# First attention: keys turned by VectorE and transfers instead of TensorE

### Which function is being tuned?

```python
def rmsnorm(x, g, eps=EPS):
    var = jnp.mean(jnp.square(x), axis=-1, keepdims=True)
    return x * jax.lax.rsqrt(var + eps) * g

def _L0_xattn_ref(hidden_states, encoder_hidden_states, Wq, Wk, Wv, Wo, gq, gk):
    q = (hidden_states @ Wq).reshape(B, Sq, H, D)
    k = (encoder_hidden_states @ Wk).reshape(B, Skv, H, D)
    v = (encoder_hidden_states @ Wv).reshape(B, Skv, H, D)
    q = rmsnorm(q, gq)
    k = rmsnorm(k, gk)
    scores = jnp.einsum('bqhd,bkhd->bhqk', q, k) * scale
    attn = jax.nn.softmax(scores, axis=-1)
    out = jnp.einsum('bhqk,bkhd->bqhd', attn, v)
    return out.reshape(B, Sq, H * D) @ Wo

x = x + jnp.tanh(g_xattn[0]) * _L0_xattn_ref(_layernorm(x), ctx_1024, ...)
x = x + jnp.tanh(g_ffn[0]) * _L0_ffn_ref(_layernorm(x), ...)
x = x + jnp.tanh(g_xattn[1]) * _L1_xattn_ref(_layernorm(x), ctx_1024, ...)
x = x + jnp.tanh(g_ffn[1]) * _L1_ffn_ref(_layernorm(x), ...)
```

### Which lines change?

- Keys: instead of four TensorE transpositions (KT) and a scaled copy out of PSUM on ScalarE (KTc), VectorE transposes 32x32 blocks of the scaled keys (TK), and transfers put the blocks in their places. The score matmul reads the keys straight from where the transfers land.
- Swaps: queries, keys and probabilities go from SBUF to SBUF in four transfers per pair of units, with no copy in DRAM. The head dimension and the keys' positions come out in another order, which the gains and a second, reordered load of the context follow.
- The copy of the keys out of PSUM (Kc) goes from VectorE to ScalarE; the squares are taken from PSUM.
- The product of the negated maximum with the queries' root (NB, 128x4) goes from VectorE to GpSimd.
- The lead-in begins with one key unit instead of four, the loop at -7 instead of -8, and the output lag is 7 instead of 8. VT and VO use the output banks, the first X and CT other banks. The context's split (CN) is made in two halves. From unit 60 the copy of the turned queries goes to VectorE.
- Key buffers are 4 instead of 5, probability buffers 3 instead of 4, squares 1 instead of 2.

```diff
-KEYS = 5
+KEYS = 4
+PROBS = 3
+LATE = 60
+FIRST_LAG = 7
...
+    opening = "LNA0 CT0 CT1 WK0 K0 WQ0 LNB0 X0 X1 Kq0 Kc0 Kr0"
+    lead = {-7: "VT0 WK1", -6: "VT1 WQ1 GN0", -5: "VT2", -4: "VT3", -2: "WQ2 WK2", 1: "CN0", 2: "CN1 WK3", 3: "WQ3", 10: "GT0"}
+    products = {-3: "VO0 VO1", -2: "VO2", -1: "VO3", 0: "VO4", 1: "VO5", 2: "VO6", 3: "VO7"}
+    norm = {2: "LA0", 3: "LA1", 4: "LA2", 5: "LA3 LM0", 6: "LB0 LB1", 7: "LB2 CT0", 8: "LB3 CT1"}
...
-        unit(v + 7, "TQ")
+    for v in range(-7, U + FIRST_LAG):
+        s = v + 2 - FIRST_LAG
+        unit(v + 6, "TQ")
+        unit(v + 5, "TK")
         unit(v, "R", "Rp")
         if v < U:
             unit(v - 1, "TV")
-        unit(v + 3, "KT")
+        unit(v + 2, "S")
+        if v + 3 < LATE:
+            unit(v + 3, "Qc")
+        unit(s + 1, "Th")
+        unit(v + 6, "Qq")
+        if 0 <= v < U - H and v % H == 9:
+            words("X0 X1", v // H + 1)
+        words(products.get(v, ""))
+        unit(s, "C")
         unit(v + 2, "Sm")
-        unit(v + 7, "Qq")
-        if 0 <= v < U - H and v % H == 8:
-            words("X0 X1", v // H + 1)
-        unit(v + 4, "KH")
-        unit(s, "C")
         unit(s + 1, "Tl")
-        if v + 7 > 3:
-            unit(v + 7, "K")
-        unit(v + 3, "KTc")
-        if v + 6 > 3:
-            unit(v + 6, "Kr")
-        unit(v + 7, "Qr")
-        unit(v + 5, "RT")
         unit(s, "Ch", "Cl")
+        if v + 3 >= LATE:
+            unit(v + 3, "Qc")
+        unit(v + 2, "NB")
+        unit(v + 7, "K", "Kq", "Kc", first=1)
         unit(s - 1, "W")
+        unit(v + 6, "Qr")
+        unit(v + 5, "RT", first=-1)
+        unit(v + 6, "KH")
+        unit(v + 7, "Kr", first=1)
         if s > 1 and s % H in (1, 15):
             words("E0" if s % H == 15 else "E1", s // H - (s % H == 1))
         unit(v + 1, "EX")
-        if v + 7 > 3:
-            unit(v + 7, "Kc", "Kq")
-        if 0 <= s < U - H and s % H == 15:
-            words("CN0", s // H + 1)
-        unit(v + 8, "Q")
+        if 0 <= s < U - H and s % H in (13, 15):
+            words("CN0" if s % H == 13 else "CN1", s // H + 1)
+        unit(v + 7, "Q")
...
+        k_turned = sb("k_turned", [P, 2, 4, 2, N // 4])
-        kt = sb("kt", [P, 2, QH * P])
+        k_blocks = sb("k_blocks", [P, 2, 4, 2, N // 4])
-        staged = [nc.dram_tensor(f"staged_{n}0", (2, P, 2 * N), F32, kind="Internal").ap() for n in ("p", "q")]
...
-            def send(p, made, source, via, sent, landed):
+            def outputs_of(t):
+                own = slice(t * QH, (t + 1) * QH)
+                sp.dma_start(w["o_raw"][:, own, :], a["L0_xattn_Wo"].rearrange("(h d) e -> d h e", d=P)[:, own, :]).then_inc(sem(f"wo_loaded{t}"), 16)
+
+            def swap(p, made, source, target, landed, free):
                 s = p % 2
                 sp.wait_ge(sem(made), 2 * p + 2)
                 if p >= 2:
-                    sp.wait_ge(sem(f"{landed}{s}"), 64 * (p // 2))
-                sp.dma_start(via[s], source[:, s, :, :, :].rearrange("p j u x -> p (j u x)")).then_inc(sem(sent), 16)
-
-            def fetch(p, via, sent, target, landed, free):
-                s = p % 2
-                if p >= 2:
                     sp.wait_ge(sem(free), 2 * p - 2)
-                sp.wait_ge(sem(sent), 16 * (p + 1))
-                rows = via[s].rearrange("(i r) (j x) -> j r i x", i=4, j=4)
-                for j in range(4):
-                    sp.dma_start(target[32 * j:32 * j + 32, s, :, :, :].rearrange("p i u x -> p i (u x)"), rows[j]).then_inc(sem(f"{landed}{s}"), 16)
-
+                for i in range(4):
+                    sp.dma_start(target[:, s, i, :, :].rearrange("p u x -> p (u x)"),
+                                 source[32 * i:32 * i + 32, s, :, :, :].rearrange("p j u x -> p j (u x)")).then_inc(sem(f"{landed}{s}"), 16)
+
...
+            for v in range(-5, U + 1):
+                if v % 2:
+                    if (v + 5) // 2 < U // 2:
+                        swap((v + 5) // 2, "q_blocks_made", q_blocks, q_turned, "q_landed", "q_copied")
+                else:
+                    if (v + 4) // 2 < U // 2:
+                        swap((v + 4) // 2, "k_blocks_made", k_blocks, k_turned, "k_landed", "s_filled")
+                    if v >= 2:
+                        swap((v - 2) // 2, "blocks_made", blocks, turned, "landed", "pt_ready")
...
-                elif name == "KT":
-                    pe.wait_ge(sem("kh_ready"), n + 1)
-                    for h in range(QH):
-                        last = nc.tensor.transpose(bank[:, h * P:(h + 1) * P], k_raw[:, n % KEYS, h * P:(h + 1) * P], core.ident[:, :])
                 elif name == "S":
-                    pe.wait_ge(sem("q_copied"), n + 1)
-                    pe.wait_ge(sem("kt_copied"), n + 1)
+                    if n < LATE:
+                        pe.wait_ge(sem("q_copied"), n + 1)
+                    else:
+                        pe.wait_ge(sem("q_copied_late"), n - LATE + 1)
+                    pe.wait_ge(sem(f"k_landed{n // 2 % 2}"), 64 * (n // 4 + 1))
                     if n >= 2:
                         pe.wait_ge(sem("exp_done"), n - 1)
                     for h in range(QH):
-                        last = nc.tensor.matmul(s_bank[n % 2][:, h * P:(h + 1) * P], q[:, n % 2, h, :], kt[:, n % 2, h * P:(h + 1) * P], start=True, stop=True)
+                        last = nc.tensor.matmul(s_bank[n % 2][:, h * P:(h + 1) * P], q[:, n % 2, h, :], k_turned[:, n // 2 % 2, :, n % 2, 32 * h:32 * h + 32],
+                                                start=True, stop=True)
...
                 elif name == "Kq":
-                    act.wait_ge(sem("k_copied"), n + 1)
-                    if n >= 2:
-                        act.wait_ge(sem("k_summed"), n - 1)
-                    nc.scalar.activation(k_sq[:, n % 2, :, 0:P], k_raw[:, n % KEYS, :].rearrange("p (h d) -> p h d", d=P), ACT.Square).then_inc(sem("k_squared"), 1)
-                elif name == "KTc":
+                    act.wait_ge(filled["K"], n + 1)
+                    if n >= 1:
+                        act.wait_ge(sem("k_summed"), n)
+                    nc.scalar.activation(k_sq[:, :, 0:P], bank[:, :].rearrange("p (h d) -> p h d", d=P), ACT.Square).then_inc(sem("k_squared"), 1)
+                elif name == "Kc":
+                    if n >= KEYS:
+                        act.wait_ge(sem("k_blocks_made"), n - KEYS + 1)
+                    nc.scalar.activation(k_raw[:, n % KEYS, :], bank[:, :], ACT.Copy).then_inc(sem("k_copied"), 1)
+                elif name == "Qc" and n < LATE:
                     if n == 0:
                         act.wait_ge(sem("gain_made"), 1)
-                    act.wait_ge(filled["KT"], n + 1)
-                    if n >= 2:
-                        act.wait_ge(sem("s_filled"), n - 1)
-                    nc.scalar.activation(kt[:, n % 2, :], bank[:, :], ACT.Copy, scale=w["gain"][:, 0:1]).then_inc(sem("kt_copied"), 1)
-                elif name == "Qc":
                     act.wait_ge(sem(f"q_landed{n // 2 % 2}"), 64 * (n // 4 + 1))
                     if n >= 2:
                         act.wait_ge(sem("s_filled"), n - 1)
                     nc.scalar.activation(by_block(q[:, n % 2, :, :]), q_turned[:, n // 2 % 2, :, n % 2, :].rearrange("p i (h t) -> p i h t", h=QH),
-                                         ACT.Copy).then_inc(sem("q_copied"), 1)
+                                         ACT.Copy, scale=w["gain"][:, 0:1]).then_inc(sem("q_copied"), 1)
...
-                elif name == "Kc":
-                    dve.wait_ge(filled["K"], n + 1)
-                    if n >= KEYS:
-                        dve.wait_ge(filled["KT"], n - KEYS + 1)
-                    nc.vector.tensor_copy(k_raw[:, n % KEYS, :], bank[:, :]).then_inc(sem("k_copied"), 1)
-                elif name in ("Kr", "Qr"):
-                    kind, squares, low = (1, k_sq, "k") if name == "Kr" else (0, q_sq, "q")
+                elif name == "TK":
+                    dve.wait_ge(sem("kh_ready"), n + 1)
+                    if n % 2 == 0 and p >= 2:
+                        dve.wait_ge(sem(f"k_landed{p % 2}"), 64 * (p // 2))
+                    nc.vector.transpose(by_quarter(k_blocks[:, p % 2, :, n % 2, :]),
+                                        k_raw[:, n % KEYS, :].rearrange("p (h j s) -> p h j s", h=QH, j=4)).then_inc(sem("k_blocks_made"), 1)
+                elif name == "Qc" and n >= LATE:
+                    dve.wait_ge(sem(f"q_landed{n // 2 % 2}"), 64 * (n // 4 + 1))
+                    dve.wait_ge(sem("s_filled"), n - 1)
+                    nc.vector.tensor_scalar(by_block(q[:, n % 2, :, :]), q_turned[:, n // 2 % 2, :, n % 2, :].rearrange("p i (h t) -> p i h t", h=QH),
+                                            w["gain"][:, 0:1], None, ALU.mult).then_inc(sem("q_copied_late"), 1)
...
                 elif name == "Sm":
                     dve.wait_ge(sem("s_filled"), n + 1)
+                    if n >= 2:
```

(116 more changed lines are left out.)

86 lines of the change are left out of this document (45 added, 41 removed).

### Where does the old version spend its time?

One profiled execution on the slowest core, in us unless ns is written; L12 is line 12 of the kernel. 1 busy time (PEld: TensorE's weight loads), 2 busy tenths in 40 slices (PEclk: granted clock), 3 DMA queues, 4 the chain that ended last, 5 costly groups with the idle time before them and its releaser, 6 DMA issues. The chain is left out here.

```text
span 1263.4 us, 23097 instructions
## 1 busy us (share of the span) xinstructions
PE 1183.2 (94%) x7395; PEld 1049.8 (83%) x7395; DVE 892.8 (71%) x2372; ACT 734.9 (58%) x2053; POOL 623.4 (49%) x592
## 2 busy tenths in 40 slices
PE   5778998998998799999999989999999998999998
PEld 3557897997997688888888888898998988888987
DVE  5578998998999666643433346667687777788858
ACT  3568997887888644332222257666566653556642
POOL 2467886886887743100000002866668776223430
PEclk8889999999999999999999999999999998999999
DMA  5445654555557420796100002434344356413435
GB/s 198 160 165 161 200 191 152 190 189 164 189 186 196 153 52 1 219 326 180 46 0 1 1 18 67 141 111 134 101 127 142 109 176 201 117 51 108 129 98 179
DMA packets 135028, 168.34 MB, mean 133 GB/s; under 512 B 22297, under 2 KB 114978, under 8 KB 134530
## 3 DMA queue, kind: packets, MB, share of 16 engines
q1 hardware_dynamic: 131506, 157.58, 40.0%
q0 software_dynamic: 3408, 9.34, 2.0%
HBM read 87.15 MB, written 79.73 MB: 132 GB/s over the span
## 5 line engine op out<-in xcount | busy, mean ns | idle before, releaser
L1583 ACT ACTIVATE act_g_f<-bank 128x512 f32<-128x512 f32 x64 | 38.2, 597 | 191.4 <-PE bank L99 191.4
L97 PE MATMUL bank<-wvo_hi,pc_hi_a 128*128 128x256 f32 x512 | 144.4, 282 | 3.7 <-DVE pc_lo_a L1173 3.6
L1644 DVE TENSOR_TENSOR hid_f<-act_g_f,bank 128x512 f32<-128x512 f32 x64 | 44.0, 688 | 143.0 <-ACT act_g_f L1583 143.0
L98 PE MATMUL bank<-wvo_lo,pc_hi_a 128*128 128x256 f32 x512 | 144.1, 281 | 0.0
L99 PE MATMUL bank<-wvo_hi,pc_lo_a 128*128 128x256 f32 x512 | 143.9, 281 | 0.0
L139 POOL TENSOR_TENSOR rstd<-mv,half 128x4 f32<-128x4 f32 x12 | 12.2, 1019 | 254.2 <-DVE mv L134 254.2
L763 ACT ACTIVATE probs_a<-bank,nbias_a,roots_a 128x128 f32<-128x128 f32 x256 | 114.2, 473 | 0.0
L905 POOL TENSOR_TENSOR roots_a<-ss_a,half 128x8 f32<-128x8 f32 x64 | 104.7, 1636 | 14.6 <-DVE ss_a L845 14.6
L97 PEld LDWEIGHTS bank<-wvo_hi,pc_hi_a 128*128 128x128 f32 x512 | 97.4, 190 | 11.5 <-DVE pc_lo_a L1173 5.9
L1113 ACT ACTIVATE probs_a<-probs_a,nmin_a 128x128 f32<-128x128 f32 x256 | 99.6, 392 | 5.7 <-DVE nmin_a L1157 5.3
L98 PEld LDWEIGHTS bank<-wvo_lo,pc_hi_a 128*128 128x128 f32 x512 | 97.2, 190 | 5.5
(11 more groups left out here) (310 smaller groups left out, 4050.3 us busy)
## 6 DMA issues: line engine op xcount, KB each, us to landing
rows_in<-blank_f SPq DMA_DIRECT2D x8, 2193.0 KB, 21.1
staged_q<-q_blocks_a SPq DMA_DIRECT2D x32, 512.0 KB, 2.7
q_turned_a<-staged_q SPq DMA_DIRECT2D x128, 128.0 KB, 2.7
staged_p<-blocks_a SPq DMA_DIRECT2D x32, 512.0 KB, 3.2
turned_a<-staged_p SPq DMA_DIRECT2D x128, 128.0 KB, 3.1
staged<-blocks_a SPq DMA_DIRECT2D x32, 512.0 KB, 2.6
turned_a<-staged SPq DMA_DIRECT2D x128, 128.0 KB, 2.9
xs_raw_f<-rows_in SPq DMA_DIRECT2D x39, 129.0 KB
```

Of the source, the lines that this page charges most:

```text
L97: nc.tensor.matmul(out, w[0], x[0], start=start, stop=False)
L98: nc.tensor.matmul(out, w[0], x[1], start=False, stop=False)
```

### What were the times without the change?

| what | value |
|---|---|
| median of three runs | 1267.21 us |
| the profiled execution's own time | 1265.14 us |
| its span in the profile | 1263.4 us |
| TensorE busy | 1183.2 us, 94% |
| VectorE busy | 892.8 us, 71% |
| ScalarE busy | 734.9 us, 58% |
| GpSimd busy | 623.4 us, 49% |
| granted TensorE clock, mean | 0.984 |
| TensorE's share of the chain that ended last | 34% |

### Faster or slower?

Run time went down by 1.2%.

The changed kernel takes 1252.26 us (median of four runs, 1249.53 to 1253.56) against 1266.05 us for the kernel before beside it: a ratio of 0.9883, 95% interval 0.9863 to 0.9903. It is faster by 14 us, about half of the 29 us that were forecast.

The account below looks back on a forecast made before the run. The prediction took TensorE to bound the steady first attention, with GpSimd longest after the change. From 1267.2 us it took 24 us for the steady units and 5 us for the lead-in: 1238 us, 1220 to 1260 for 8 in 10.

Parts of the forecast that it names:

- 24 us out of the steady part: First attention: about 5.65 us a unit, 0.35 to 0.4 less, over 64 units 24 us.
- 5 us out of the lead-in: Lead-in: fewer users of banks that squared queries hold (TensorE waits 19.9 us) and a shorter opening give 5 us back.
- TensorE bounds the steady part: Steady first attention: TensorE busy 48.39 of 50 us, about 5.8 us of a unit of about 6.0 us.
- GpSimd takes the bias product: Steady unit: product adds about 0.4 us, GpSimd reaches 5.5 us as longest engine; a unit takes about 5.65 us.
- removing the key transpositions from TensorE: Steady unit: four key transpositions leave TensorE, 0.45 to 0.6 us a unit, bringing it to about 5.3 us.
- Feared: Steady unit: product costs GpSimd 1.0 us and exponentials wait; 6.3 us a unit, kernel 1283 us; chance of slower 0.10.

Follow-up runs that it names:

- the fastest kernel: Changed kernel with reciprocal ahead of key transposition and context product ahead of scores, 1215.82 us; with the bias product also back on VectorE, 1212.22 us.
- with two banks: Kernel with the reciprocal first, its key and query projections and preparation in turn in two PSUM banks and not three: 1236.01 us (0.9751).

### Why was the prediction right in its direction and half off in its size?

The forecast was 1238 us, from 1267.2 by 24 us out of the steady part and 5 us out of the lead-in. The kernel took 1252.26 us. The direction was right for a reason that was the smaller one in the forecast. The larger term had the wrong sign: from the first to the last unit's reciprocal the kernel before took 370.8 us and the changed one 373.4. That the time still fell between 1220 and 1260 us was luck, since the lead-in and the drain gave what the steady part did not.

- **The main cause of the gain is the lead-in:** the first reciprocal, which marks the first unit's softmax, comes at 45.96 us and not at 59.87, 13.9 us earlier, where 5 us were forecast. With the old order of loads and steps in the opening put back, the first query projection starts at 19.79 us and not at 13.31, the first reciprocal at 53.01, and the kernel takes 1257.83 us: that order is 5 to 7 us of the 13.9, since kernels with the same opening reach that point up to 2.1 us later than the changed one. The forecast had put the 5 us on PSUM banks that wait for the squared queries, and on the shorter opening. That wait is gone from the projections (19.9 us before), but with the preparation put back into the shared banks the first reciprocal came at 48.02 us, no later than in other kernels with this opening. The rest (one key unit at the start and not four, one loop step less, a direct swap) wasn't tried alone. TensorE's clock doesn't make the difference: its mean granted clock up to the first reciprocal (0.5 is 1.2 GHz, the lower level) was 0.86 before and 0.92 after, but in the kernel before with its context product moved, which has the same opening, it was 0.95, and the first reciprocal came at 62.84 us.
- **Forecast: TensorE bounds the steady part, at about 6.0 us a unit.** TensorE did bound it, but 6.0 us was an average over a stretch with group changes. A plain unit, one of the 64 away from a change to the next group of 16, took 5.54 us, with TensorE busy 44.33 of 44.33 us in eight of them, and three group changes about 8 us more each. One count of records over 130 us hid both numbers.
- **Forecast: GpSimd takes the bias product, comes to 5.5 us and becomes the longest engine; 5.65 us a unit.** This is the step that failed: it took a unit to be as long as its longest engine, and put the waits between engines at 0.15 us a unit. The product took 0.20 us and not 0.4, and GpSimd was busy 5.07 us a unit, less than TensorE and ScalarE. But a unit took 6.03 us, 0.49 more than before. In VectorE's fixed order the new key transposition stands ahead of the reciprocal; it waits for GpSimd to scale the keys, and GpSimd's next step waits for the reciprocal. The two queues made one loop: 5.14 us on GpSimd, 0.64 from the start of the transposition to that of the reciprocal, and 0.24 for the reciprocal and the hand-overs are 6.02. With the two steps swapped the kernel took 1234.45 us, 5.55 us a unit; with the reciprocal one step later 1284.73 us, 6.62 us a unit.
- **Forecast: removing the key transpositions from TensorE shortens the unit, by 0.45 to 0.6 us of TensorE's time.** True only once two loops are open. With the reciprocal first a unit still took 5.55 us, by a second loop: exponentials, scores, context product, its split, exponentials. With the context product ahead of the scores as well it took 5.10 us and the kernel 1215.82 us, a ratio of 0.9597 (0.9578 to 0.9616). There TensorE is busy throughout again, 40.76 us for eight units instead of 44.33. The same move on the kernel before gave 1272.15 us, so what was removed from TensorE does pay, some 0.44 us a unit.
- **Feared: GpSimd, now between the maximum and the exponentials, takes 1.0 us for the product, a unit 6.3 us and the kernel 1283 us.** (By its own terms, 0.3 us over 64 units and 5 us back, that sum is 1281.) It did not happen: the product took 0.20 us, and with it back on VectorE the kernel took 1251.07 us. The product's 0.81 us on VectorE, which I took as work saved, was mostly a wait for the 128x512 GpSimd instruction that ran beside it: beside GpSimd's 128x8 power it took 0.14 us there, and the fastest kernel with it on VectorE took 1212.22 us against 1215.82, with overlapping intervals. So its move is no shown part of the gain.
- **Not foreseen: the group changes.** They went from about 8.3 us to 0.3 us each. This isn't shown to come from their new placing: with most of the old placing (and the reciprocal first) the kernel took 1232.72 us and with two banks 1236.01, against 1234.45. As soon as the first loop is open, a change costs 3.9 us again, and 5.6 us with both open. So half or more of what they gave is work that fits into the idle time that the loop makes in every unit, and no saving beside the 0.49 us that each unit pays for it. The other part goes with two waits of TensorE in each change, 2.0 us for squared queries and 1.6 us for the context's split, which shrank to 0.9 us and to nothing; which edit did that stays open.
- **The drain** from the last reciprocal to the end is 4.2 us shorter. That was in no term; the output lag is 7 there and not 8, but it wasn't undone alone.

The Trainium skill, "Perfetto Trace Analysis", section "Identifying the Most-Contended Engine", takes the engine with the highest occupancy as the one to optimise, and adds that for TensorE the share of matmuls alone is a poor measure of how near it is to its peak. It agrees with the kernel before (TensorE 48.39 of 50 us), and not with the one after, where the three highest stand at 43.80, 43.11 and 42.48 and the loop is the limit. Its section "Optimization Strategy" asks what semaphore the gaps on an engine wait for. On GpSimd that names the reciprocal, but it does so in both kernels: 24.8 us before, where TensorE was busy throughout and the wait cost nothing, and 18.6 us after. What tells them apart is the new wait of VectorE for GpSimd, 27.5 us, which closes the loop.

### What carries over to other kernels?

When work moves to another engine, its place in that engine's fixed order counts as much as its length: ask what the instructions behind it release, and who waits for them. After such a move, look for a pair of engines that wait for each other once a unit, and add up once around; if it is longer than every engine's own sum, look for a swap in one order: here it gave 18 us, and the bias product put back on VectorE 1 us, within the noise. A wait that stood there before the change as well, as GpSimd's did, tells little by itself; look for the one that is new. Read a period from the spacing of one record in a plain stretch, not from a count over a stretch that has group changes in it.

### What did the runs show of the hardware?

- A row's duration can hold a wait for another engine. The same 128x4 product on VectorE took 0.83 us in the kernel before and 0.69 us in the changed kernel with the product put back on VectorE, each time ending 0.02 us after the 128x512 GpSimd instruction beside it. In the fastest kernel with the product on VectorE it took 0.14 us, though it started 0.10 us into a GpSimd power of 128x8 that ran for 1.63 us. Both its inputs lie in SBUF. VectorE's maxima and block transpositions kept their 0.65 and 0.68 to 0.71 us beside GpSimd. The Trainium skill, "SBUF — State Buffer", section "Who interferes with whom", says that a VectorE instruction with two SBUF inputs contends with a GpSimd instruction that reads SBUF. The records beside the 128x512 instructions agree; those beside the power, which reads SBUF too, do not, so here it counts which GpSimd instruction it is.
- GpSimd's product of the same 128x4 took 0.20 us, a product of 128x512 1.04 us and a power of 128x8 1.64 us: on that engine the operation can count for more than the size.
- A delay early in the lead-in is passed on in the main: with the old opening order the first reciprocal came 7.05 us later, and the kernel was 5.6 us slower.
